# x and the weights of Q, K and V loaded with three neighbouring rows per partition

**Trace summary.** How to read it: one execution, slowest core, us unless ns; L and a number is a source line. 1 busy time by engine, 2 the same in 40 slices (tenths; PEclk the granted TensorE clock), 3 DMA queues, 4 the chain that set the end, 5 groups by cost and what they waited for, 6 DMA issues and landing times.

```text
span 256.2 us, 3699 instructions; the slowest of 8 cores (254.2 to 256.2 us)
## 1 busy us (share of the span) xinstructions
PE 244.4 (95%) x1297; PEld 183.7 (72%) x1297; DVE 189.5 (74%) x409; ACT 120.8 (47%) x232; POOL 76.3 (30%) x94
## 2 busy tenths in 40 slices
PE   7999999999999999999789999999999999999990
PEld 7867756665555664565346678899999888899990
DVE  4478697788868989999977499968356677527554
ACT  4454487546374757467497754441011134331111
POOL 3000354701010126043922391017553330067000
PEclk9999999999999999999999999999999999999997
DMA  5999510041332272302215034503300005000100
GB/s 140 268 236 286 129 36 4 8 133 22 93 102 60 82 155 55 96 3 63 61 65 184 0 124 123 156 0 99 88 15 30 33 17 154 0 3 4 57 31 31
DMA packets 14274, 20.79 MB, mean 81 GB/s; under 512 B 1454, under 2 KB 10160, under 8 KB 14256
## 3 DMA queue, kind: packets, MB, share of 16 engines
q1 hardware_dynamic: 13628, 18.39, 25.1%
q0 software_dynamic: 624, 2.17, 3.3%
q10 hardware_dynamic: 4, 0.00, 0.0%
HBM read 17.38 MB, written 1.57 MB: 74 GB/s over the span
## 4 chain that ended last, share of the span: by engine, by line
PE 84%; DVE 10%; issue 2%; ACT 1%; POOL 1%; DVEq 0%; POOLq 0%
PE fill_ps L938 24%; PE score_ps L938 13%; PE fill_ps L1096 12%; PE score_ps L1030 12%; PE ctx_ps L1044 9%; PE ctx_ps L1096 7%; DVE probs L798 3%; PE score_ps L914 3%; DVE score_ps L788 2%; PE fill_ps L1001 1%; PE fill_ps L1007 1%; DVE actl L833 1%; DVE h_rows L751 1%; PE fill_ps L994 1%; DVE h_rows L747 1%
## 5 line engine op out<-in xcount | busy, mean ns | idle before, releaser
L656 ACT ACTIVATE probs<-probs 128x512 f32<-128x512 f32 x64 | 38.5, 630 | 31.9 <-DVE probs L798 31.6
L788 DVE CUSTOM_DVE_ANT_0 score_ps<-score_ps,adj_q 128x512 f32<-128x512 f32 x64 | 42.9, 711 | 10.8 <-PE score_ps L1030 10.6
L798 DVE TENSOR_TENSOR probs<-score_ps,adj_k 128x512 f32<-128x512 f32 x64 | 41.0, 681 | 2.0 <-PE score_ps L1030 1.9
L1044 PE MATMUL ctx_ps<-probs,values 128*64 128x512 f32 x128 | 31.0, 605 | 0.0
L1030 PE MATMUL score_ps<-q_parts,k_parts 49*128 49x512 f32 x192 | 29.1, 407 | 1.5 <-DVE probs L798 1.4
L475 POOL TENSOR_TENSOR values<-values,gamma_b 128x384 f32<-128x384 f32 x8 | 8.1, 1018 | 70.5 <-ACT values L622 70.5
L1030 PEld LDWEIGHTS score_ps<-q_parts,k_parts 49*128 49x128 f32 x192 | 16.7, 185 | 8.2 <-DVE probs L798 5.5
L1096 PE MATMUL fill_ps<-w2h,acth 128*128 128x384 f32 x60 | 20.1, 335 | 0.0
L1096 PE MATMUL fill_ps<-w2h,actl 128*128 128x384 f32 x60 | 20.1, 334 | 0.0
L1096 PE MATMUL fill_ps<-w2l,acth 128*128 128x384 f32 x60 | 20.0, 334 | 0.0
L833 DVE TENSOR_TENSOR actl<-act_f,acth 128x512 fp32r<-128x512 f32 x24 | 18.8, 785 | 0.8
(11 more groups left out here) (166 smaller groups left out, 541.7 us busy)
## 6 DMA issues: line engine op xcount, KB each, us to landing
raw_ff<-in_L_gnn_w_dram SPq DMA_DIRECT2D x12, 384.0 KB, 3.2
adj_q<-in_adj_dram SPq DMA_DIRECT2D x8, 256.0 KB, 5.4
adj_k<-in_adjT_dram SPq DMA_DIRECT2D x8, 256.0 KB, 8.5
x_in<-in_xT_dram SPq DMA_DIRECT2D x6, 256.0 KB, 7.1
x_res<-in_x_dram POOLq DMA_DIRECT2D x2, 768.0 KB, 6.1
x_res<-in_x_dram SPq DMA_DIRECT2D x2, 768.0 KB, 4.6
out_dram<-h_rows SPq DMA_DIRECT2D x8, 192.0 KB, 1.9
k_parts<-k_parts SPq DMA_DIRECT2D x10, 60.0 KB
```

The source lines that it names most:

```text
L656: act.activation(probs[:, slot, h, :], probs[:, slot, h, :], ACT.Exp).then_inc(exp_done, 1)
L788: dve.tensor_tensor_reduce(out=score_ps[u % 2][h][:], in0=score_ps[u % 2][h][:], in1=adj_q[:, i, :], scale=-1.0, scalar=BIG, op0=ALU.add, ...
L798: dve.tensor_tensor(probs[:, x_no % PROB_SLOTS, h, :], score_ps[u % 2][h][:], adj_k[:, i, :], ALU.add)\
L1044: last = pe.matmul(ctx_ps[HALF * h:HALF * (h + 1), :], values[:, b, kc, HEADS[pair][h], :], probs[:, x_no % PROB_SLOTS, h, :], start=(kc = ...
```

**Starting point.**

| what | us |
|---|---|
| time before, median of 3 runs (lowest, highest) | 258.7 (258.6, 259.14) |
| the profiled execution's own time | 257.94 |
| its slowest core's span (core 1) | 256.2 |
| spans of cores 0, 2, 3, 4, 5, 6, 7 | 254.2, 255.7, 255.8, 256.1, 254.3, 256.0, 254.2 |
| TensorE busy (share of the span) | 244.4 (95%) |
| VectorE busy | 189.5 (74%) |
| ScalarE busy | 120.8 (47%) |
| share of TensorE in the chain that ended last | 84% |

**Computes.**

```python
q = split_heads(x @ wq + bq)
k = split_heads(x @ wk + bk)
v = split_heads(x @ wv + bv)
scores = jnp.einsum('bhqd,bhkd->bhqk', q, k) * scaling + adj[:, None, :, :]
attn = jax.nn.softmax(scores, axis=-1)
ctx = jnp.einsum('bhij,bhjd->bhid', attn, v).transpose(0, 2, 1, 3).reshape(b, n, d)
y = _rmsnorm(x + ctx @ wo + bo, alpha1, gamma1)
y = _rmsnorm(y + jax.nn.silu(y @ w1 + b1) @ w2 + b2, alpha2, gamma2)
return _layernorm(x + y, axis=-1)
```

**Change tried.** Chunk c now holds rows c, c + 3, c + 6, ... of the 384, for x and for the three weights alike, so that each partition reads three neighbouring rows, which is one run of memory. The weights are loaded whole and x as one transfer with one semaphore. The order of the loads becomes wk, x, wq, wv, then all of adj. The first tile of K is issued whole in step -9, the first tile of Q after it, with three products of zeros ahead of it; two waits with five products of zeros ahead of the first tile are gone. ScalarE and VectorE split wq behind x instead of ahead of it.

```diff
-SPREAD = {("K", 0, 0): (-9, -8, -7), ("Q", 0, 0): (-9, -8, -7), ...
+SPREAD = {("K", 0, 0): (-9, -9, -9), ("Q", 0, 0): (-8, -8, -7), ...
         def split(w, raw, hi, lo, scale):
-            return [(raw, w.rearrange("(c p) n -> p c n", p=P))], [(raw, hi, lo)], scale
+            return [(raw, w.rearrange("(p c) n -> p c n", p=P))], [(raw, hi, lo)], scale
         def split_heads(...):
-            return [(raw[:, :, cols], w.rearrange("(c p) n -> p c n", p=P)[:, :, cols])], parts, scale
+            return [(raw, w.rearrange("(p c) n -> p c n", p=P))], parts, scale
+        LOADED_WITH = {3: 0, 4: 1}
             def load_x(b):
-                for c in range(DC):
-                    sp.dma_start(x_in[:, c, :], xT[b, c * P:(c + 1) * P, :]).then_inc(x_loaded[b][c], 16)
+                sp.dma_start(x_in[:], xT[b].rearrange("(p c) n -> p c n", p=P)).then_inc(x_loaded[b], 16)
             load_weight(0)
+            load_x(0)
             load_weight(1)
-            load_x(0)
-            load_weight(3)
-            load_adj_q(0, 0)
-            load_weight(4)
-            load_adj_q(0, 1)
             load_weight(WV)
-            for i in range(2, QT):
+            for i in range(QT):
                 load_adj_q(0, i)
         # ScalarE and VectorE: split_hi(1) and split_lo(1) move behind the splits of x
         # TensorE
             keep_busy(2)
-            pe.wait_ge(weights_hi[1], w_hi_count(1))
-            keep_busy(4)
-            pe.wait_ge(x_loaded[0][0], 16)
-            keep_busy(1)
...
+                    if (kind, i, b) == ("Q", 0, 0) and 0 in parts:
+                        keep_busy(3)
                     fill(kind, i, b, parts, bank)
```

More of the change, by code:

```diff
@@ L49 @@
 SLOT_COLS = slice(2 * DH, 2 * DH + SLOTS)
-NEAR = SLOT_COLS.stop + 2 * SPARE
 def lent_runs(first, count):
@@ L84 @@
 FIRST = -9
-SPREAD = {("K", 0, 0): (-9, -8, -7), ("Q", 0, 0): (-9, -8, -7), ("K", 1, 0): (-6, -6, -6), ("K", 2, 0): (-5, -5, -5),
+SPREAD = {("K", 0, 0): (-9, -9, -9), ("Q", 0, 0): (-8, -8, -7), ("K", 1, 0): (-6, -6, -6), ("K", 2, 0): (-5, -5, -5),
           ("Q", 1, 0): (-4, -4, -4), ("Q", 2, 0): (-3, -3, -3), ("V", 0, 0): (-2, -2, -2), ("V", 1, 0): (-2, -1, -1),
@@ L207, in gnn_layer @@
         slots_copied, slots_turned, slots_hi, slots_lo = sem("slots_copied"), sem("slots_turned"), sem("slots_hi"), sem("slots_lo")
-        x_loaded = [[sem(f"x_loaded{b}_{c}") for c in range(DC)] for b in range(B)]
+        x_loaded = [sem(f"x_loaded{b}") for b in range(B)]
         x_res_loaded = sem("x_res_loaded")
@@ L247, in split, with split_heads @@
         def split(w, raw, hi, lo, scale):
-            return [(raw, w.rearrange("(c p) n -> p c n", p=P))], [(raw, hi, lo)], scale
-        def split_heads(w, raw, hi, lo, scale, cols, tiles, slot_at=None):
+            return [(raw, w.rearrange("(p c) n -> p c n", p=P))], [(raw, hi, lo)], scale
+        def split_heads(w, raw, hi, lo, scale, tiles, slot_at=None):
             kept = raw[:, :, 2 * DH * (1 + tiles.start):2 * DH * (1 + tiles.stop)] if tiles.start else raw[:, :, 0:2 * DH]
@@ L268, in split_wo @@
             return [(raw[p:p + n, c, :], wo[row:row + n, :]) for c, p, row, n in runs], [(raw, hi, lo)], 1.0
-        FIRST_COLS, OTHER_COLS = slice(0, NEAR), slice(NEAR, D)
-        SPLITS = [split_heads(wk, raw_wk, wkh, wkl, 1.0, FIRST_COLS, slice(0, 1), 0),
-                  split_heads(wq, raw_wq, wqh, wql, SCALE, FIRST_COLS, slice(0, 1), SLOTS),
+        SPLITS = [split_heads(wk, raw_wk, wkh, wkl, 1.0, slice(0, 1), 0),
+                  split_heads(wq, raw_wq, wqh, wql, SCALE, slice(0, 1), SLOTS),
                   split(wv, raw_wv, wvh[:, :, 0:D], wvl[:, :, 0:D], 1.0),
-                  split_heads(wk, raw_wk, wkh, wkl, 1.0, OTHER_COLS, slice(1, TILES)),
-                  split_heads(wq, raw_wq, wqh, wql, SCALE, OTHER_COLS, slice(1, TILES)), split_wo(raw_wo, woh[:], wol[:])]
+                  split_heads(wk, raw_wk, wkh, wkl, 1.0, slice(1, TILES)),
+                  split_heads(wq, raw_wq, wqh, wql, SCALE, slice(1, TILES)), split_wo(raw_wo, woh[:], wol[:])]
         WV, WO = 2, 5
+        LOADED_WITH = {3: 0, 4: 1}
         def chunks(raw):
@@ L569, in split_hi @@
                 loads, parts, scale = SPLITS[i]
-                act.wait_ge(weights_loaded[i], 16 * len(loads))
+                act.wait_ge(weights_loaded[LOADED_WITH.get(i, i)], 16 * len(loads))
                 for raw, hi, _ in parts:
@@ L574, in split_x @@
             def split_x(b, c):
-                act.wait_ge(x_loaded[b][c], 16)
+                act.wait_ge(x_loaded[b], 16)
                 act.activation(xT_parts[b][0][:, c, :], x_in[:, c, :], ACT.Copy).then_inc(xT_hi, 1)
@@ L595, in _ @@
             split_hi(0)
-            split_hi(1)
             act.wait_ge(bias_turned, 1)
@@ L601, in _ @@
                 split_x(0, c)
+            split_hi(1)
             act.wait_ge(bias_ready, 2)
@@ L770, in _ @@
             split_lo(0)
-            split_lo(1)
             for c in range(DC):
@@ L774, in _ @@
                 dve.tensor_tensor(xTl[:, c, :], x_in[:, c, :], xTh[:, c, :].bitcast(F32), ALU.subtract).then_inc(xT_lo, 1)
+            split_lo(1)
             dve.wait_ge(bias_ready, 2)
```

**Predicted.** The prediction took TensorE's first fourteen microseconds to decide, their cost being carried to the end as TensorE hardly idles afterwards. A possible 1.15 us loss, passed on by half as +0.6, gave 259.3 us, range 257.7 to 260.8.

**Effect.** New time over old: 1.0222, so slower.

The changed kernel takes 264.32 us, the median of 4 runs (263.81 to 264.62), against 258.72 us before (258.6 to 259.14). The ratio is 1.0222, with a 95% interval of 1.0189 to 1.0255: the change makes the kernel 5.6 us slower. The profiled execution, 264.26 us, has one die 1% longer than the other and so counts as a slow run, but the four that do not count as slow (263.81 to 265.38 us) show the same low clocks, a mean of 0.985 or less on 26 of their 32 cores.

The account below looks back on a forecast made before the run.

Parts of the forecast that it names:

- x lands at 6.5 to 7.2 us: Start, loads: wk and x, 1.38 MB at 260 to 300 GB/s from about 1.9 us, put all of x there then.
- The dummies end at 6.7: Start, TensorE: the zero products left after the cut end at 6.7 us, before x's first part is rounded at about 7.4.
- the 0.7 forecast: Start, TensorE: one idle time of some 0.7 us between the last dummies and K's first product.
- The clock's rise slips to about 13, a loss of 1.15 us: Start, some cores: a new pause delays the rise from 10.6 us, so Q ends near 15.0 instead of 13.85.
- a short pause ahead of 5.77 us: Start of core 1 before the change: TensorE's short pause seemed to have cost it its early clock rise.
- The share passed on is a half: Whole kernel: half of the 1.15 us start loss reaches the measured time, +0.6 us.

**Why the prediction was wrong.**

The forecast was 259.3 us, within 257.7 to 260.8, with slower as the likeliest side. The side was right; the time, 264.32 us, is 5 us off and out of the range.

**The main cause.** x as one transfer keeps TensorE from its first product while its clock is at the low level or falls to it, and the delayed work then meets the clock so that it falls once more in the middle. On the slowest core this is 3.4 us ahead of the first scores and 2.8 us behind them. In the kernel before, x made one transfer (with the rows laid out for it) is enough for a loss of the same size: 263.72 us against 258.12 beside it, x there at 8.7 to 10.2 us instead of the first chunk at 6.1 to 7.3. Loading the weights whole does the same by another way: the bias rows and wk come late (5.8 and 6.1 us on one core, against 3.3 to 4.4). The changed kernel has a ratio of 1.0222 to the kernel before. With only x cut up again it had 1.0141, with only the weights cut up 1.0184, with both 1.0091, and with both cut up and the idle stretch in the middle filled 0.9993 (0.9975 to 1.0012), the time of before. So some 3.4 us hung on the two transfers and some 2.5 us on the fall in the middle that stayed with the new timing.

**"x lands at 6.5 to 7.2 us": too early.** This is the step that failed first; x was there at 8.9 on the slowest core. I took the bytes of wk and x, 1.38 MB, divided them by 260 to 300 GB/s, and let nothing else move meanwhile. The rate was a little lower (222 to 279 GB/s, 255 on average, from 2 us until x was there on the slowest core, at 8.9), and more had to move. In that time the stretches add up to (222 + 277 + 255) x 2 + 279 x 0.9 = 1.76 MB, some 0.4 MB more than wk and x. The trace's packets show whose it was: 215 rows of 4.6 KB, the length of the weights' rows, had begun by then, and wk has 128; the 87 others, 0.40 MB, are of the weights issued behind x. So these were served beside x, and one semaphore for 768 KB waits for the last of it. ScalarE began on x at 7.2 to 9.3 us on the eight cores.

**"The dummies end at 6.7": the bias was taken to come as before.** It had been at 3.3 to 4.0 us and came at 4.0 to 5.8, though its transfers are of 1.5 KB and were untouched. So TensorE had two idle times, not one, 2.18 and 1.23 us on the slowest core instead of the 0.7 forecast. With the first columns ahead again the bias came at 3.0 to 4.2. The Trainium skill, page "DMA: Bandwidth & Descriptors", section "Queues, rings and completion order", says that an engine drains a whole packet of one queue before it turns to the next queue; the late bias behind rows of 4.6 and 6 KB agrees with that, though no run here took the row length alone. The same page of the Trainium skill has the rule, in the section "Bandwidth", to batch transfers to 1 MiB or more for three quarters of the peak rate, which speaks for x as one transfer. Here x as one transfer of 768 KB brought K's first product to 9.5 to 11.0 us, against 7.4 to 9.2 with three of 256 KB.

**"The clock's rise slips to about 13, a loss of 1.15 us": right mechanism, too small.** The last rise came at 11.7 to 15.5 us, and K's second tile started at 17.3 instead of 15.0. With the idle time of the start filled by dummies, the way from K's first product to the first scores shrank from 9.8 to 7.3 us, so the low clock was 2.5 us of the 3.4. The forecast took a short pause ahead of 5.77 us to be what had cost core 1 its early rise before the change. The trace does not bear that out: core 0 had the same pause, dummies again from 5.73, and its clock rose at 5.6. What set the two cores apart stays open. The page "TensorE: Matmul & The Clock Gate" of the Trainium skill, section "HAM oscillation — how this bites in real kernels", tells of matmuls throttled again after waits for DMA; the granted clock of 0.50 from 10 to 14 us behind such waits agrees with that.

**"The share passed on is a half": it was all of it.** The slowest core started its scores 3.4 us later, and nothing behind them made up for it. The forecast halved the loss because only some of the cores would meet it, without a row for the half; what counts is the slowest core, and it met all of it.

**Left out: the middle.** No term of the sum was about anything behind 14 us, since TensorE is nearly always at work there. The clock fell again at 128 to 132 us on five of eight cores, for 2.0 to 2.9 us each, at an idle stretch of 1.55 us that was in the kernel before too and cost it no clock in its profiled execution. On the slowest core this was 2.8 us of the loss.

**What to carry to other kernels.**

- For the transfer that the first product waits for, bytes over rate is a lower bound: what is issued behind it moves beside it, and small transfers of other queues wait too. Cut it so that work can begin on the first piece, and put ahead only the columns that are needed.
- A kernel that lives on TensorE pays twice for a late start, in time and in clock. Whether dummies, or real work, can bridge the wait is as important as the wait itself.
- After a change of the start, read the granted clock of the whole kernel, core by core. An idle stretch in the middle that was harmless may no longer be so, because the work has moved against the clock; six small products in it gave back 1.0%, some 2.5 us, here.

**What the hardware showed that I had not expected.**

- The clock fell in the middle for idle stretches of only 1.55 and 0.98 us, at DMA shares of 0.3. The fall went with the time between the clock's rise and the first scores, in bands: 23 of 23 cores at 3.3 to 5.0 us, none of 19 at 5.1 to 6.0, 3 of 3 at 6.3 to 6.7; with all later work moved by 1.3 us, none of 8 at 3.9 to 4.8 and 6 of 6 at 5.0 to 5.3. With the stretch of 1.55 us filled, no core of 88 showed a mean clock under 0.986, against 16 of 32 at 0.984 or less without.
- With whole transfers of long rows the slowest core moved more bytes from 4 to 6 us (277 GB/s against 180) and as many from 6 to 8 (255 against 257), and every single thing that was waited for came later: bias, wk and x. How much of this is the length of the rows and how much the single semaphore stays open.
- The mean granted clock of a core near 0.99 does not mean that the start was at the high level: core 5 of the changed kernel has 0.994, the best of the eight, and ran K at 0.43 us a product. The profile counts the clock only from its first rise, 13.7 us there; the spacing of the products shows what came ahead of it. The 0.992 to 0.994 of the kernel before hide the same: on five of its cores the first rise is at 9.6 to 10.7 us.
